# Attention on one core: where P V of the step before stands among a step's score matmuls

**Profile.** One profiled execution on the slowest core, in us unless ns is written; L12 is line 12 of the kernel. 1 busy time (PEld: TensorE's weight loads), 2 busy tenths in 40 slices (PEclk: granted clock), 3 DMA queues, 4 the chain that ended last, 5 costly groups with the idle time before them and its releaser, 6 DMA issues. The chain is left out here.

```text
span 2006.7 us, 36878 instructions
## 1 busy us (share of the span) xinstructions
PE 1929.4 (96%) x10576; PEld 883.1 (44%) x10576; DVE 1602.1 (80%) x2356; ACT 1280.8 (64%) x2470; POOL 406.0 (20%) x781
## 2 busy tenths in 40 slices
PE   7989999999999999889999898999999999999997
PEld 4643333333333333367777553333333333333344
DVE  5388999989999988167777647899999999999834
ACT  2327777777787777733333232778777777777763
POOL 1100000000000000134443200000255065235413
PEclk9969999999999999889999895999999999999999
DMA  7631211221111121000000053112112211112102
GB/s 263 197 95 35 42 33 34 39 52 34 35 39 34 34 53 33 1 1 1 0 0 0 24 152 68 35 35 41 34 34 52 38 34 41 33 34 46 14 2 84
DMA packets 82938, 93.27 MB, mean 46 GB/s; under 512 B 38960, under 2 KB 51898, under 8 KB 82874
## 3 DMA queue, kind: packets, MB, share of 16 engines
q1 hardware_dynamic: 81920, 91.70, 19.5%
q10 hardware_dynamic: 960, 0.85, 0.1%
HBM read 60.49 MB, written 32.01 MB: 46 GB/s over the span
## 5 line engine op out<-in xcount | busy, mean ns | idle before, releaser
L878 ACT ACTIVATE scratch<-psum 128x512 f32<-128x512 f32 x2048 | 1067.0, 604 | 370.1 <-PE psum L810 369.3
L919 DVE TENSOR_REDUCE minus_max<-psum 128x1 f32<-128x1024 f32 x1024 | 1205.9, 1219 | 119.7 <-PE psum L758 119.5
L810 PE MATMUL psum<-q_stack,k_stack 50*128 50x512 f32 x2048 | 802.7, 466 | 3.4 <-ACT scratch L878 0.5
L758 PE MATMUL psum<-k_stack,q_stack 48*128 48x512 f32 x2048 | 698.2, 454 | 13.5 <-DVE minus_max L919 6.9
L784 PE MATMUL psum<-scratch,v_group 128*32 128x512 f32 x4096 | 549.7, 609 | 7.2 <-ACT scratch L863 2.0
L758 PEld LDWEIGHTS psum<-k_stack,q_stack 48*128 48x128 f32 x2048 | 321.6, 192 | 525.8 <-DVE minus_max L919 484.0
L810 PEld LDWEIGHTS psum<-q_stack,k_stack 50*128 50x128 f32 x2048 | 335.9, 185 | 189.6 <-ACT scratch L878 156.7
L725 POOL TENSOR_TENSOR max_parts<-turned,zeros 128x32 fp32r<-128x32 f32 x64 | 16.1, 252 | 875.2 <-DVE turned L925 875.2
L784 PEld LDWEIGHTS psum<-scratch,v_group 128*32 128x32 f32 x4096 | 82.6, 108 | 140.8 <-issue 72.3
L1330 DVE SCALAR_TENSOR_TENSOR scratch<-psum,v_res,scratch 128x256 f32<-128x256 f32 x256 | 108.7, 477 | 26.3 <-PE psum L1100 10.8
L1098 PE MATMUL psum<-k_stack,x_pieces 128*128 128x512 f32 x256 | 107.3, 419 | 1.5 <-DVE x_pieces L1338 1.5
(11 more groups left out here) (143 smaller groups left out, 1378.8 us busy)
## 6 DMA issues: line engine op xcount, KB each, us to landing
q_stack<-q_parts SPq DMA_DIRECT2D x384, 64.0 KB, 2.2
k_stack<-k_parts SPq DMA_DIRECT2D x192, 128.0 KB, 4.2
q_parts<-scratch SPq DMA_DIRECT2D x16, 1024.0 KB, 4.2
k_parts<-scratch SPq DMA_DIRECT2D x8, 1024.0 KB, 4.4
x_res<-in_x SPq DMA_DIRECT2D x8, 512.0 KB, 6.8
q_stack<-max_parts SPq DMA_DIRECT2D x256, 4.0 KB
out<-x_res SPq DMA_DIRECT2D x8, 512.0 KB, 3.0
expert_w_sb<-in_expert_w SPq DMA_DIRECT2D x2, 1024.0 KB
```

The source lines that it names most:

```text
L758: ins = pe.matmul(m.psum[:, S_BANK + 2 * slot + kh, :], m.q_stack[rows, half_r % 4, pair, t * P:(t + 1) * P], m.k_stack[rows, half_r // 2 ...
L810: pe.matmul(m.psum[:, bank, :], m.k_stack[rows, r // 2 % 2, h // 2, s * P:(s + 1) * P], m.q_stack[rows, r % 4, h // 2, :], start=True, sto ...
L878: act.activation(probs[s % P_SLOTS][:, h, :], m.psum[:, st_ring(r, i)[0], :], ACT.Exp, scale=SCALE).then_inc(exp_done, 1)
L919: dve.tensor_reduce(m.minus_max[:, par, unit:unit + 1], banks, AX.XY, ALU.max, negate=True).then_inc(item_done, 1)
```

**Old kernel.**

| what | value |
|---|---|
| time, median of three runs | 2010.48 us (2008.59 to 2010.48) |
| profiled execution: time, span | 2008.53 us, 2006.7 us |
| PE busy | 1929.4 us (96%) |
| DVE busy | 1602.1 us (80%) |
| ACT busy | 1280.8 us (64%) |
| granted TensorE clock, mean | 0.968 of full speed |
| 440 us of the first attention (400 to 840 us) | PE 435.87, DVE 365.88, ACT 343.77 us busy, clock 1.00 |

**Task.**

```python
# layer 0
q = (x @ Wq).reshape(n, s, H, DH)
k = (x @ Wk).reshape(n, s, H, DH)
v = (x @ Wv).reshape(n, s, H, DH)
attn = jnp.einsum('nqhd,nkhd->nqkh', q, k) * scale
attn = jax.nn.softmax(attn, axis=-2)
z = jnp.einsum('nqkh,nkhd->nqhd', attn, v).reshape(n, s, d)
...
# layer 1
dist = jnp.einsum('bhqd,bkd->bhqk', q, k) * scale
dist = jax.nn.softmax(dist, axis=-1)
att = jnp.einsum('bhqk,bkd->bhqd', dist, v)
```

**Patch.** The diff moves `pv` of the step before, and with it the last `pv` of the half before, from behind the fourth pair to a place between the third and the fourth pair. `PV_AT = 3` counts pairs: pair 3 is kh 1 of unit 1 beside the fourth score matmul. Outside of the halves (`not on`) it stays behind the units.

```diff
@@ attention
     OUT_STEP, OUT_PLACE = 2, 12
+    PV_AT = 3
...
+            def one_before(J, r, s):
+
+                if s >= 1 and 0 <= r < HALVES:
+                    pv(J, r, s - 1)
+                if s == 0 and 0 <= r - 1 < HALVES:
+                    pv(J, r - 1, KT - 1)
+
...
                     for side in range(2 if on else 0):
                         for kh in range(2):
+                            if 2 * side + kh == PV_AT:
+                                one_before(J, r, s)
                             if units:
                                 _, _, unit, index, slot = units[side]
                                 unit_half(J, unit, index, slot, half_r, kh)
                             elif kh == 0 and side < len(FOLDS[r, s]):
                                 fold_step(pe, FOLDS[r, s][side])
                             st(J, r, s, 2 * side + kh)
-                    if s >= 1 and on:
-                        pv(J, r, s - 1)
-                    if s == 0 and 0 <= r - 1 < HALVES:
-                        pv(J, r - 1, KT - 1)
+                    if not on:
+                        one_before(J, r, s)
```

**After the run.** The changed kernel takes 2369.92 us (2358.86 to 2377.36, four runs) against 2009.53 us before: a ratio of 1.18, 95% interval 1.1768 to 1.1833. The forecast was 2288 us with a range of 2215 to 2330: the direction is right, the time is 82 us too low and outside of the range.

The account below looks back on a forecast made before the run. The prediction took a new ring through unit 1's half filled bank pair to bound each attention step at 3.17 us; 273 us from 488 steps plus part of 13 us for the output made about 280 us, so 2288 us, range 2215 to 2330.

Parts of the forecast that it names:

- the ring of the exponentials: Attention steps: fourth score matmul, exponential, third score matmul, P V; claimed to stay at 2.61 us and no longer bind.
- The size of the ring: Attention steps: unit 1's second half, reduction, next first half, third score matmul, P V; claimed 3.17 us a step, 0.56 more.
- The output step: Step reading the output bank waits for VectorE's normalisation behind the later unit 1: some 0.2 us worse in 64 halves, 13 us.
- its own count of 488 steps: Attention steps with units inside the 32 halves, over 2 layers: 488 of 512, each 0.56 us longer, 273 us.
- 6.5 us were added for the output: Wait for VectorE's normalisation of the output: 13 us over 64 halves, of which half may be hidden behind the earlier P V.

**Why the forecast had the right cause and too short a time.**

**The main cause.** The slowdown of 18% comes from splitting unit 1 around P V; some 315 of the 360 us are the longer steps that this makes, the rest lies in the last two halves of each attention. A unit is two matmuls that fill a pair of banks with scores for the row maximum; VectorE can reduce it only when both are done, and the next unit for that pair must wait for the reduction. With P V between the two, the chain second half, reduction, next first half, score matmul, P V closes on itself and sets the step at 3.31 us instead of 2.61. Shown from three sides: with the unit kept whole and P V still between the third and the fourth score matmul the step was 2.61 us again and the time 2057.8 us; with only the second half moved behind P V, and all four score matmuls ahead of it, the step was 3.47 us at full clock; with the reduction cut from 1219 to 685 ns the step of the changed kernel fell by 0.52 us, to 2.79.

**That the ring of the exponentials doesn't bind: right.** The forecast said that the ring fourth score matmul, exponential, third score matmul, P V stays at 2.61 us. With the unit whole and the scores in the new order exactly 2.61 us was measured. ScalarE's idle time ahead of the exponentials, 369 us before and 684 after, was 401 us with the unit whole: it is a consequence of the longer step.

**The size of the ring: too small, and this step of the forecast failed.** The forecast added 0.54 + 1.18 + 0.05 + 0.41 + 0.99 to 3.17 us; the trace after has 0.53, 1.28, 0.09, 0.42 and 0.99. Two terms were wrong. The reduction was taken as half of a row of two that lasts 2.36 us, but the first of a pair takes 1.22 and the release 0.06 more, so that term is 1.28 and not 1.23. And the third score matmul doesn't start with the unit's first half that was waited for but 0.09 us behind it in the step shown; that term was missing. In the steps where this offset is 0.01 us or less the step is 3.24 us. The trace of before held both: a mean reduction of 1219 ns, and a unit's first half at 1503.38 with its score matmul at 1503.46, though one step later, at 1506.00, the two start together.

**The output step: too large.** The forecast added 0.2 us a half (eight steps) for the step that waits for VectorE's normalisation of an output. From P V to P V that step took 3.23 us before (1512.43 to 1515.66) and 3.98 us after (2166.14 to 2170.12), 0.62 and 0.67 above a plain step: 0.05 worse. Against it, the step with ScalarE's copy of the output was 0.15 longer than a plain one before (1507.05 to 1509.81) and is no longer now, and one plain step of most halves lasts 3.24 us. So what a half holds beside eight plain steps fell from 0.77 to 0.62 us, and a half grew by 5.45 us where the forecast had 8 x 0.56 + 0.2 = 4.7.

The 58 halves from the first output to the last but two of each attention grew by 313 us in all; with the old order kept in the last two halves of each attention, where few units are left, the kernel was 315 us slower than before (2326.0 against 2011.2 us). The forecast's sum for all of this was 280 us. That it came within 35 us is partly luck. By its own count of 488 steps the step's missing 0.14 us is 68 us. Two other terms were too large. 24 of these steps lie outside of the 58 halves, 17 us at 0.70 each, and of that some 4 us show: the first outputs of the attentions come 2.3 and 1.7 us later. And 6.5 us were added for the output, where 58 x 0.15 = 9 us went off.

**The clock: not in the sum at all, the second step that failed.** The other 44 us come from the end of each attention. In the changed kernel TensorE waits there 1.3 to 1.4 us for the last split unit, the granted clock falls to 0.50 (1.2 GHz), and the two last outputs of both attentions together take 139.8 us instead of 89.3, in the execution that was profiled. Of these 50.5 us some 9 come with P V moved and the unit whole, at full clock; the other 42 are the split unit and the lower clock, which no run took apart. With the old order in those halves the clock stays at 1.00 and the time is 2326.0 us, inside the forecast's range of 2215 to 2330; with the new order there the time is 2369.9 us, outside. So 280 forecast, 35 net from the mis-sized terms and 44 from the end of the attentions, where the clock fell, make the measured 360 us within 2 us. The forecast knew from its profile that this kernel's clock isn't always granted in full, and asked nothing of what a new wait could do to it.

The Trainium skill, "TensorE: Matmul & The Clock Gate", in its section on the clock gate, says that the slow clock is the default and that activity releases it, and names two states of this gate. The traces agree on the two levels: 0.50 and 1.00 are what whole stretches show, and values between them where a stretch holds a change. On the release they show that matmuls alone didn't bring it at once: the changed kernel stayed at 0.50 from 2256 to 2264 us with the PE row busy throughout.

The Trainium skill, "Perfetto Trace Analysis", section "Optimization Strategy", says that the same gap repeating on the engine that should be saturated can mean that too little PSUM is at hand for the next tile. This trace agrees in that the wait of 1.28 us that recurs in every step is for a pair of banks. But there are as many banks as before, when the wait was 0.26 us, and with the unit whole it is 0.27 to 0.30 us: what changed is how long a pair is held.

**What stays open.** Whether the single wait of 1.3 to 1.4 us brings the clock down by itself or only along with the sparser matmuls around it was not separated; the run with the old order in the last halves removes both. The length of the wait alone doesn't decide: with the unit whole and P V moved TensorE waited 2.00 us for ScalarE's copy of an output near the end of the first attention and kept the clock at 1.00, with the unit split and the reduction cut to 685 ns it waited 2.00 us at the same place and the clock fell to 0.50. Each of these was seen in one execution.

**What to carry to other kernels.**

Before moving work between two matmuls, look at whether they fill one buffer together. If so the buffer is held for the time of the moved work, and its whole chain (last fill, reader's latency, release, next fill, moved work) has to be added up against the present step; the reader may idle a third of the time and still be in it. Add every start offset that a woken instruction shows in the trace of before, since a term of 0.1 us in 500 steps is 50 us, and when a change puts new waits on TensorE, keep a margin for a stretch at the lower clock and look first at phases where it already has little to do.

**What the hardware showed that was not expected.**

The clock was lost on short waits and not won back at once by busy time as the profile counts it. In the changed kernel the matmul starts are 1.81 us apart where it falls (2251.68 to 2253.49, 1.31 us of it idle); from 2256 to 2264 the PE row is busy for all 8.00 us and the clock stays at 0.50; it is back at 1.00 only from about 2297 us. With only the unit's second half moved, whole attention stretches settled at either level with the same instructions: 400 us from 1600 to 2000 at 0.50 with halves of 42.2 us, and 300 us from 400 to 700 at 1.00 with halves of 28.96 us. Each attention had both: the first was at 0.50 from 200 to 300 us, the second at 1.00 from 2350 to 2600. PE is busy 368.97 of 400 us at the low clock and 235.66 of 300 at the high one, since the matmuls last longer, so a fuller PE row went with the lower clock. One order had two speeds, 46% apart here (42.2 over 28.96). What set the level was not found, and as this order was run once, how its stretches fall in another execution isn't known.
